# Four graphs through four layers on each core: some low parts moved to VectorE, W1 loaded in halves, the last stage of two graphs by tiles, new instruction orders

### What is the reference?

```python
# per graph: x (256, 256), adj (256, 256); every layer: x = layernorm(x + layer(x, adj))
def L0(x, adj):                        # hypergraph convolution, twice
    H = (adj != 0); w = adj[0]
    conv = lambda x, W, b: Dn * (H @ (Be * (H.T @ (x @ W.T)))) + b   # Dn = 1/(H@w), Be = 1/H.sum(0)
    h = layer_norm(relu(conv(x, W1, b1)), gamma, beta)               # 512 features
    return conv(h, W2, b2) + x
def L1(x, adj):                        # three graph convolutions
    x = relu(adj @ (x @ W1) + b1); x = relu(adj @ (x @ W2) + b2)
    return adj @ (x @ W3) + b3
def L2(x, adj):
    agg = (adj @ x) / max(adj.sum(-1), 1e-6)
    return relu(concat([x, agg]) @ W.T)
def L3(x, adj):                        # attention over nodes
    s = (x @ w) @ a; A = s[:, None] + s[None, :]
    A = exp(leaky(tanh(A / 8) * 8, 0.1)) * adj
    A = A / A.sum(-1) * adj.sum(-1)
    return A @ x @ w
```

### What does the change do?

- Ten low parts move from POOL to DVE: `x1l` of graphs 0, 2, 3, `Vl/1`, `aTl/2`, `hTl1/3`, `X2l` of 0 and 2, `X1l/3`, `Al/3`.
- The shift of LayerNorms 1 to 3 was two POOL instructions (minus the mean, then times the scale); now it is one on DVE.
- W1 is loaded, rounded and split in two halves.
- For graphs 1 and 3 (`LATE`) the two tiles of R lie in two PSUM banks, and rounding, split, products with w, last aggregation, root and output go tile by tile; both output tiles are made by DVE.
- The idle products after the first two steps of PE (`ones`) go from 5 to 3, and all five orders are new: adj of graph 1 is loaded first, and all four `K` products stand ahead of the first `U`.

```diff
+LATE = (1, 3)
 FIRST_PRODUCTS = 10
-IDLE_PRODUCTS = 5
+IDLE_PRODUCTS = 3
...
 ORDER_SP = """
-    adj/0 x/0 adj/2 adj/1 W1 b1 x/2 adj/3 W2 x/3 x/1 vectors WT C2 h_away/0 C3 h_home/0 w C1 h_away/1 h_away/2
-    h_home/1 h_home/2 h_away/3 h_home/3 store1/0 store1/2 store0/2 store1/1 store0/0 store0/1 store1/3 store0/3
+    adj/1 adj/0 x/0 adj/3 W1b adj/2 W1a b1 x/1 x/3 x/2 W2 vectors h_away/0 C1 WT h_home/0 h_away/2 h_away/1 C2
+    h_home/2 h_home/1 w C3 h_away/3 h_home/3 store0/0 store1/2 store0/2 store1/1 store0/1 store1/0 store0/3 store1/3
 """
 ORDER_PE = """
-    Ka/0 K/0 ones Ka/2 K/2 Z/0 Ka/1 K/1 U1a/0 U1/0 U0/0 sums hT0/0 Ka/3 K/3 Z/2 sumsT Z/1 U1a/2 U1a/1 U1/1 U0/1 U1/2 U0/2
-    hT0/1 Z/3 Pa/0 Pm/0 Pb/0 hT0/2 U1a/3 U1/3 U0/3 ya/0 y/0 Pa/1 Pm/1 Pb/1 Pa/2 hT0/3 Pm/2 Pb/2 Z1a/0 Z1/0 ya/1
...
-    agga/3 agg/3 s_row/1 Oa/0 O1/0 Ra/2 R/2 O0/0 s_row/3 Oa/2 O1/2 O0/2 Ra/1 R/1 Oa/1 O1/1 O0/1 Ra/3 R/3 Oa/3 O1/3
-    O0/3
+    Ka/1 K/1 Ka/0 K/0 ones Ka/3 K/3 Z/0 Ka/2 K/2 U1a/0 U1/0 U0/0 Z/1 hT0/0 sums Z/2 sumsT U1a/1 U1/1 U1a/2 U0/1 U1/2
+    U0/2 Z/3 hT0/2 hT0/1 Pa/0 Pm/0 Pb/0 U1a/3 U1/3 U0/3 ya/0 y/0 Pa/2 Pm/2 Pb/2 hT0/3 Pa/1 Pm/1 Pb/1 ya/2 y/2 Z1a/0
...
+    agga/3 agg/3 s_row/1 Oa/0 O1/0 Ra/2 R/2 O0/0 s_row/3 Oa/2 O1/2 O0/2 Ra/1 R0/1 R1/1 O0/1 O1/1 Ra/3 R0/3 R1/3 O0/3
+    O1/3
 """
 ORDER_SC = """
-    xh/0 BHl/0 Kh/0 BHl/2 aTh/1 W1h BHl/1 Zh/0 aTh/0 Kh/1 Kh/2 xh/2 BHl/3 h1/0 h0/0 xh/1 aTh/3 xh/3 Kh/3 Zh/2 aTh/2
...
-    leaky/2 Rh/0 x3h/2 exp/2 x3/1 Ah/2 tanh/1 leaky/1 x3h/1 exp/1 Rh/2 x3/3 Ah/1 tanh/3 leaky/3 x3h/3 exp/3 Rh/1
-    Ah/3 Rh/3 out0/2 out0/0 out0/1 out0/3
+    aTh/1 BHl/1 xh/0 BHl/0 Kh/1 Kh/0 BHl/3 W1h1 aTh/3 W1h0 BHl/2 Zh/0 xh/1 Kh/2 xh/3 Kh/3 aTh/0 xh/2 h1/0 h0/0
...
+    tanh/2 leaky/2 x3h/2 exp/2 Rh/0 Ah/2 x3/1 tanh/1 leaky/1 x3h/1 exp/1 Rh/2 x3/3 Ah/1 tanh/3 leaky/3 x3h/3 Rh0/1
+    Rh1/1 exp/3 Ah/3 Rh0/3 Rh1/3 out0/2 out0/0
 """
 ORDER_DV = """
-    HT/0 Be/0 BHh/0 HT/2 Be/2 BHh/2 dmax/0 drec/0 Dn/0 Kl/0 HT/1 Be/1 BHh/1 W1l gh Zl/0 HT/3 Be/3 dmax/2 Upre1/0
...
-    qinv0/0 q1/0 q0/0 t4_1/0 t4_0/0 bn4_1/0 bn4_0/0 aggr4/0 qinv1/2 qinv0/2 q1/2 q0/2 t4_1/2 t4_0/2 A/3 Rl/1 bn4_1/2
-    bn4_0/2 aggr4/2 qinv1/1 qinv0/1 q1/1 q0/1 t4_1/1 t4_0/1 bn4_1/1 bn4_0/1 nb4/0 aggr4/1 Rl/3 out1/0 nb4/1 out1/1
-    nb4/2 out1/2 qinv1/3 qinv0/3 q1/3 q0/3 t4_1/3 t4_0/3 bn4_1/3 bn4_0/3 aggr4/3 nb4/3 out1/3
+    HT/1 Be/1 BHh/1 HT/0 Be/0 BHh/0 HT/3 Be/3 BHh/3 dmax/0 drec/0 Dn/0 Kl/0 HT/2 dmax/1 Be/2 BHh/2 W1l1 W1l0 drec/1
...
+    bnh/1 hTl0/1 Upre1/3 aggrh/1 t1/0 Upre0/3 bn1/0 aggr1/0 V/2 hB1/3 nb1/0 bnh/3 hTl0/3 aggrh/3 x1l/0 V/1 t1/2
+    Z1l/0 bn1/2 aggr1/2 Vl/1 aTl/2 hTl1/3 nb1/2 t1/1 bn1/1 aggr1/1 x1l/2 V/3 S2l/0 nb1/1 wsub Z1l/2 va t1/3 bn1/3
+    aggr1/3 X2l/0 vrow Z1l/1 S3l/0 nb1/3 x1l/3 S2l/2 S2l/1 vsum degc/0 t2/0 bn2/0 aggr2/0 X2l/2 Z1l/3 nb2/0 S3l/2
...
+    t4_0/2 bn4_1/2 Rl0/1 Rl1/1 nb4/0 A/3 bn4_0/2 out1/0 qinv0/1 aggr4/2 Al/3 qinv1/1 q0/1 q1/1 t4_0/1 t4_1/1 nb4/2
+    Rl0/3 Rl1/3 bn4_0/1 bn4_1/1 aggr4_0/1 out1/2 aggr4_1/1 out0/1 qinv0/3 out1/1 qinv1/3 q0/3 q1/3 t4_0/3 t4_1/3
+    bn4_0/3 bn4_1/3 aggr4_0/3 aggr4_1/3 out0/3 out1/3
 """
 ORDER_GP = """
-    Bel/0 w_colh/0 w_coll/0 xl/0 Bel/2 w_colh/2 w_coll/2 Bel/1 w_colh/1 w_coll/1 xl/2 Bel/3 w_colh/3 w_coll/3 aTl/1
...
-    rs3/0 nb3/0 s8/0 x2l/1 rs2/3 nb2/3 x3l/0 x2l/3 rs3/2 nb3/2 s8/2 Al/0 rs3/1 nb3/1 s8/1 x3l/2 Al/2 rs3/3 nb3/3
-    s8/3 x3l/1 Al/1 x3l/3 Al/3 rs4/2 rs4/0 rs4/1 rs4/3
+    Bel/1 w_colh/1 w_coll/1 Bel/0 w_colh/0 w_coll/0 xl/0 Bel/3 w_colh/3 w_coll/3 Bel/2 w_colh/2 w_coll/2 xl/1 xl/3
+    xl/2 xb/0 aTl/1 xb/1 rsh/0 hTl1/0 aTl/0 C1l Vl/0 rsh/2 hTl1/2 rsh/1 hTl1/1 rs1/0 Vl/2 xb/2 rsh/3 xb/3 C2l C3l
+    rs1/2 X1l/0 x1b/2 rs1/1 Vl/3 x1l/1 WTl rs1/3 X1l/2 aTl/3 X1l/1 x1b/0 rs2/0 X2l/1 x2l/0 rs2/2 x1b/1 rs2/1 X2l/3
+    x2l/2 rs3/0 s8/0 x1b/3 x2l/1 wl rs2/3 x3l/0 x2l/3 rs3/2 s8/2 Al/0 rs3/1 s8/1 x3l/2 Al/2 rs3/3 s8/3 x3l/1 Al/1
+    rs4/0 x3l/3 rs4/2 rs4_0/1 rs4_1/1 rs4_0/3 rs4_1/3
 """
...
+        R_ = [[ps[q][:, m, 0:N] if q in LATE else bank[q][0][:, m, :] for m in range(T)] for q in range(LANES)]
...
-                weights_split("W1")
+                weights_split("W1a")
                 pe.wait_ge(*after("Zh", q))
-                product([(1, ps[q][:, 1, :], True, True)], op[q], W1p, T, FH, passes=LEFT_HIGH,
+                product([(1, ps[q][:, 1, :], True, True)], op[q], W1p, [0], FH, passes=LEFT_HIGH, stop=False)
+                weights_split("W1b")
+                product([(1, ps[q][:, 1, :], True, True)], op[q], W1p, [1], FH, passes=LEFT_HIGH, start=False,
                         stop=False).then_inc(pe_done[q], 1)
...
+            def mixed(q, tiles, passes, start=True, stop=True):
+
+                for m in tiles:
                     for i, j in passes:
                         for k in range(T):
                             last = nc.tensor.matmul(
-                                bank[q][0][:, m, :], x3_left[m][q][i][:, k, :], AP_[q][j][:, k, :],
-                                start=start and m == 0 and (i, j) == passes[0] and k == 0,
-                                stop=stop and m == T - 1 and (i, j) == passes[-1] and k == T - 1)
+                                R_[q][m], x3_left[m][q][i][:, k, :], AP_[q][j][:, k, :],
+                                start=start and (m == 0 or q in LATE) and (i, j) == passes[0] and k == 0,
+                                stop=stop and (m == T - 1 or q in LATE) and (i, j) == passes[-1] and k == T - 1)
...
+            def r_tile_end(m):
+
+                def step(q):
+                    pe.wait_ge(*after("Al", q))
+                    mixed(q, (m,), RIGHT_LOW, start=False).then_inc(pe_done[q], 1)
+                return step
+
+            def late_out_first(q):
+
+                weights_split("w")
+                pe.wait_ge(sum_column_set, 1)
+                first = banks(q)[:1]
+                pe.wait_ge(*after("Rl0", q))
+                product(first, op[q], wp, [0], F + 2, stop=False)
+                pe.wait_ge(*after("Rh1", q))
+                product(first, op[q], wp, [1], F + 2, passes=LEFT_HIGH, start=False, stop=False)
+                pe.wait_ge(*after("Rl1", q))
+                product(first, op[q], wp, [1], F + 2, passes=LEFT_LOW, start=False).then_inc(pe_done[q], 1)
+
+            def late_out_second(q):
+
+                pe.wait_ge(*after("Rl1", q))
+                product(banks(q)[1:], op[q], wp, T, F + 2).then_inc(pe_done[q], 1)
...
+            def r_high(m):
+
+                def step(q):
+                    act.wait_ge(*after(f"R{m}", q))
+                    nc.scalar.activation(op[q][0][:, m, :], R_[q][m], ACT.Copy).then_inc(sc_done[q], 1)
+                return step
...
+            def weight_low(name, low, raw, high):
+
+                def step():
+                    dve.wait_ge(high_set[name], 1)
+                    less(low, raw, high).then_inc(low_set[name], 1)
+                return step
...
+            def rows_low(high):
+
+                def step(q):
+                    dve.wait_ge(*after(high, q))
+                    less(rows[q][1][:, :, 0:F], cur[q][:, :, :], rows[q][0][:, :, 0:F]).then_inc(dv_done[q], 1)
+                return step
...
+            def w1_low(k, name):
+
+                def step():
+                    dve.wait_ge(high_set[name], 1)
+                    nc.vector.tensor_tensor(W1p[1][:, k, :], raw_W1[:, k, :], f32(W1p[0][:, k, :]), ALU.subtract)\
+                        .then_inc(low_set[name], 1)
+                return step
...
+            def shift(n):
+
+                def step(q):
+                    dve.wait_ge(*after(f"rs{n}", q))
+                    nc.vector.scalar_tensor_tensor(col(q, NB), mv(q)[:, :, 0], -1.0, col(q, RS), ALU.mult, ALU.mult)\
+                        .then_inc(dv_done[q], 1)
...
+            def r_low(m):
+
+                def step(q):
+                    dve.wait_ge(*after(f"Rh{m}", q))
+                    nc.vector.tensor_tensor(op[q][1][:, m, :], R_[q][m], f32(op[q][0][:, m, :]), ALU.subtract)\
+                        .then_inc(dv_done[q], 1)
+                return step
...
+            def tile_aggregate(t):
+
+                def step(q):
+                    own(q, f"bn4_{t}")
+                    nc.vector.bn_aggr(mv(q)[:, t, :], st(q, WHOLE)[:, t, :]).then_inc(dv_done[q], 1)
+                return step
+
+            def tile_out(t):
+
+                def step(q):
+                    dve.wait_ge(*after(f"rs4_{t}" if q in LATE else "rs4", q))
+                    nc.vector.tensor_scalar(hid[q][:, t, :], tmp[q][:, t, :], mv(q)[:, t, 0:1], col(q, RS)[:, t:t + 1],
+                                            ALU.subtract, ALU.mult).then_inc(dv_done[q], 1)
+                return step
...
-                    if aggr in ("aggr1", "aggr2", "aggr3"):
-                        nc.gpsimd.tensor_tensor(col(q, NB), mv(q)[:, :, 0], minus_one[:, :], ALU.mult)
                     nc.gpsimd.tensor_tensor(col(q, RS), mv(q)[:, :, 1], minus_half[:, :], ALU.pow)\
```

(80 more changed lines are left out.)

53 lines of the change are left out of this document (20 added, 33 removed).

### What did one profiled run look like?

One profiled execution on the slowest core, in us unless ns is written; L12 is line 12 of the kernel. 1 busy time (PEld: TensorE's weight loads), 2 busy tenths in 40 slices (PEclk: granted clock), 3 DMA queues, 4 the chain that ended last, 5 costly groups with the idle time before them and its releaser, 6 DMA issues.

```text
span 128.8 us, 2583 instructions; the slowest of 8 cores (127.6 to 128.8 us)
## 1 busy us (share of the span) xinstructions
PE 117.1 (91%) x892; PEld 111.7 (87%) x892; DVE 93.6 (73%) x282; ACT 88.2 (68%) x173; POOL 90.3 (70%) x137
## 2 busy tenths in 40 slices
PE   6787999999999999989999999999999999997700
PEld 6676899789999999989999999999999999877600
DVE  0586999998999896943721282794888588898971
ACT  4465859719354935479797278979979899993241
POOL 5331175999488999897599999949706748967420
PEclk9999999999999999999999999999999999999997
DMA  3979974542260230000000000000000000000063
GB/s 92 239 191 363 324 263 121 136 156 81 86 161 1 81 81 8 0 0 0 0 5 0 0 0 5 3 0 0 0 5 0 0 0 0 3 5 0 3 213 113
DMA packets 6301, 8.82 MB, mean 68 GB/s; under 512 B 528, under 2 KB 3600, under 8 KB 6288
## 3 DMA queue, kind: packets, MB, share of 16 engines
q1 hardware_dynamic: 6288, 8.66, 21.8%
HBM read 6.56 MB, written 2.10 MB: 67 GB/s over the span
## 4 chain that ended last, share of the span: by engine, by line
PE 30%; POOL 29%; DVE 12%; ACT 10%; issue 7%; DMA 7%; SPq 1%; POOLq 1%; DVEq 0%
PE ps L324 22%; POOL op_low L1140 9%; DMA raw_W<-in_W_columns_dram 7%; POOL small L1219 5%; POOL tmp L1210 4%; POOL rows_low L1140 4%; DVE stats L946 2%; PE ps L450 2%; PE ps L540 2%; DVE tmp L987 2%; DVE tmp L1060 2%; POOL WT_low L1140 2%; ACT cur L630 2%; ACT op_high L656 1%; DVE op_low L917 1%
## 5 line engine op out<-in xcount | busy, mean ns | idle before, releaser
L1140 POOL TENSOR_TENSOR rows_low<-cur,rows_high 128x512 fp32r<-128x512 f32 x16 | 19.1, 1195 | 9.4 <-ACT rows_high L643 5.5
L917 DVE TENSOR_TENSOR op_low<-ps,op_high 128x512 fp32r<-128x512 f32 x20 | 13.6, 682 | 13.0 <-ACT op_high L686 12.9
L1140 POOL TENSOR_TENSOR op_low<-hid,op_high 128x512 fp32r<-128x512 f32 x12 | 15.9, 1328 | 4.2 <-ACT op_high L656 4.2
L1219 POOL TENSOR_TENSOR small<-small,minus_half 128x2 f32<-128x2 f32 x20 | 13.8, 692 | 4.2 <-DVE small L1076 4.2
L686 ACT ACTIVATE op_high<-ps 128x512 fp32r<-128x512 f32 x20 | 11.8, 588 | 7.0 <-PE ps L324 4.3
L630 ACT ACTIVATE cur<-tmp,small 128x256 f32<-128x256 f32 x16 | 8.7, 593 | 1.5 <-POOL small L1227 1.4
L711 ACT ACTIVATE hid<-ps,raw_W 128x256 f32<-128x256 f32 x16 | 6.7, 472 | 4.4 <-PE ps L324 4.4
L656 ACT ACTIVATE op_high<-hid 128x512 fp32r<-128x512 f32 x12 | 7.6, 632 | 0.7 <-DVE hid L978 0.4
L720 ACT ACTIVATE hid<-hid 128x512 f32<-128x512 f32 x8 | 5.0, 627 | 4.1 <-DVE hid L926 2.2
L649 ACT ACTIVATE rows_high<-cur 128x512 fp32r<-128x512 f32 x12 | 7.6, 630 | 0.3
L1218 POOL TENSOR_TENSOR small<-small,minus_one 128x2 f32<-128x2 f32 x12 | 2.4, 201 | 7.2 <-DVE small L955 7.0
(11 more groups left out here) (193 smaller groups left out, 425.1 us busy)
## 6 DMA issues: line engine op xcount, KB each, us to landing
adj<-in_adjT_dram SPq DMA_DIRECT2D x4, 256.0 KB, 5.5
cur<-in_x_dram SPq DMA_DIRECT2D x4, 256.0 KB, 9.5
h_blocks<-raw_W SPq DMA_DIRECT2D x4, 256.0 KB, 2.0
raw_W<-h_blocks SPq DMA_DIRECT2D x4, 256.0 KB, 3.4
out_dram<-hid SPq DMA_DIRECT2D x8, 128.0 KB, 1.8
raw_C<-in_C_dram SPq DMA_DIRECT2D x3, 256.0 KB, 5.0
raw_W<-in_W_columns_dram SPq DMA_DIRECT2D x1, 518.0 KB, 8.5
raw_W<-in_W2T_dram SPq DMA_DIRECT2D x1, 512.0 KB, 9.6
```

Source lines behind the costliest of these rows:

```text
L917: nc.vector.tensor_tensor(op[q][1][:, :, :], bank[q][0], f32(op[q][0][:, :, :]), ALU.subtract).then_inc(dv_done[q], 1)
L1140: return nc.gpsimd.tensor_tensor(dst, whole, f32(high), ALU.subtract)
L1219: nc.gpsimd.tensor_tensor(col(q, RS), mv(q)[:, :, 1], minus_half[:, :], ALU.pow)\
```

### How fast was the old version?

| | before |
|---|---|
| time, median of 3 runs (lowest to highest) | 131.37 us (131.31 to 132.74) |
| time of the profiled execution | 130.62 us |
| its span in the profile, slowest core (all cores) | 128.8 us (127.6 to 128.8) |
| granted TensorE clock, mean by core | 0.983 to 0.995 |
| busy: PE / DVE / ACT / POOL | 117.1 / 93.6 / 88.2 / 90.3 us |
| busy, 0 to 13 us: PE / DVE / ACT / POOL | 9.80 / 6.59 / 6.92 / 4.61 us |
| busy, 120 to 128.8 us: PE / DVE / ACT / POOL | 1.92 / 5.29 / 2.78 / 1.44 us |
| first product of the graphs starts | 5.84 us |
| chain that ended last, by engine | PE 30%, POOL 29%, DVE 12%, ACT 10%, issue 7%, DMA 7% |
| matmuls | 892 |
| op_low on POOL / on DVE, mean of one (128x512) | 1328 / 682 ns |
| loads: adj, x (256 KB each), W1 (518 KB), issue to landing | 5.5, 9.5, 8.5 us |

### What happened to the run time?

The kernel now needs 2.0% more time.

| | before | changed |
|---|---|---|
| time, median (lowest to highest) | 131.38 us (131.31 to 132.74), 4 runs | 134.1 us (133.65 to 134.87), 4 runs |
| ratio, 95% interval | | 1.0197 (1.014 to 1.0254) |
| span of the profile, slowest core (all cores) | 128.8 us (127.6 to 128.8) | 132.2 us (130.0 to 132.2) |
| busy: PE / DVE / ACT / POOL | 117.1 / 93.6 / 88.2 / 90.3 us | 119.3 / 110.1 / 88.0 / 77.9 us |
| chain that ended last | PE 30%, POOL 29%, DVE 12% | PE 44%, DVE 27%, DMA 11%, POOL 4% |

The account below looks back on a forecast made before the run. The prediction took TensorE to bound most of the kernel; gains of 0.3 (low parts and LayerNorm chains), 1.0 (start) and 0.5 us (end) sum to 1.8 us, from 131.4 to 129.6 us, range 127.9 to 131.3 us.

Parts of the forecast that it names:

- TensorE bounds most of the kernel; the low parts that leave GpSimd become slack, 0.3 us.: Saturated part: ten low parts off GpSimd and a shorter chain of each LayerNorm mostly become slack, gaining 0.3 us.
- The fourth product K goes into the idle start, and W1 comes in halves: 1.0 us.: Start: eight matmuls moved ahead of the first U gain 0.9 us, halved W1 rounding and split 0.1 us.
- The end gains 0.5 us.: Graph 3's end: Al on VectorE and overlapping tiles, less ScalarE's earlier rounding and another root, gain net 0.5 us.
- the second root: End of the kernel: an additional root on GpSimd, caused by the tiles, adds up to 0.69 us.
- The strongest way to the other side: VectorE stalls in strict order at 110 to 120 us and W1 lands a microsecond later: 131.9 us.

### Why the prediction missed

The prediction said 129.6 us, 1.8 us faster; measured were 134.1 us, 2.7 us slower and outside the range. **The main cause: GpSimd and VectorE hold each other up when VectorE's instruction takes two operands from SBUF, and the change put ten subtractions and twelve shifts of that kind on VectorE.** With only the instruction form of the shifts, of nine of the ten low parts and of the product of w and a altered, so that GpSimd doesn't hold them, each as long as the original when that meets no GpSimd instruction (when it is free), or longer (but for the product, 0.41 in place of 0.42 us for a half), at the same places in the same order, the kernel took 130.95 us: the ratio to the kernel before went from 1.0197 to 0.9983. With the shifts alone altered it was 1.0134, so about 0.6 points of the 2.1 went with the shifts (the intervals of these two overlap) and 1.5 with the low parts and that product. With the low parts altered and the product left as it was, the kernel took 134.05 us: the product then met GpSimd's longest instruction, and TensorE waited 2.2 us for it (ratio 1.0232). Two other forms of the low parts, with one operand from SBUF, were still held (0.42 us free and up to 1.54, 0.54 free and up to 1.58), and yet the kernel took 130.94 and 131.9 us, ratios 1.0022 and 1.0029. The subtraction was left out of the low parts in all of these but the one with the shifts alone, so they measure the cause and are no kernels to use. How much of it is VectorE being held, and how much GpSimd (its roots of two elements went from a mean of 848 to 700 ns in the run without holds), was not parted.

The level time is a sum of two things that don't belong together. Without the holds TensorE gains 1.6 us on the kernel before between 50 and 110 us, and this pays for the 1.5 us that it is further behind at 50 us, which no run gave back.

The Trainium skill has this in SBUF — State Buffer, section Who interferes with whom: a VectorE instruction with two SBUF inputs contends with a GpSimd instruction that reads SBUF, the ports that they share are an exclusive lock, and the order of issue decides which of the two blocks. The traces agree: a shift of two elements took 1.23 us and ended with GpSimd's subtraction, at 55.31 and 55.30 us. One pair shows no hold of VectorE: its subtraction that began at 53.41 us took its free 0.68 us, while a root ran on GpSimd from 52.89 to 54.04 us, 1.15 in place of 0.69 us. The same section says that `tensor_scalar` can take the shared ports as well, except in the form that writes out its accumulator. That too agrees: the plain form took 0.42 to 1.54 us for 128x512, the one with a row sum 0.37 to 0.42 us for each 128x256 beside GpSimd.

Step by step:

- **"TensorE bounds most of the kernel; the low parts that leave GpSimd become slack, 0.3 us."** The first half was right: relieving GpSimd could give only what TensorE lacked. The price was wrong. The 682 ns for a low part on VectorE came from rows whose whole operand lies in PSUM; the moved ones have both in SBUF. Ten of them took 11.1 us, the twelve shifts 571 ns each in place of about 150. Between 50 and 75 us TensorE ran 189 matmuls in place of 204. So this term was not 0.3 us gained but 1.2 us lost: from 50 to 110 us TensorE fell 2.9 us further behind, where the kernel before lost 1.7. Without the holds it lost 0.1 us there: the gain to be had was not 0.3 but 1.6 us, and the holds ate it and more.
- **"The fourth product K goes into the idle start, and W1 comes in halves: 1.0 us."** The eight matmuls did move ahead. But the first product with W1 (U) began at 14.1 us in place of 12.7 (means of the cores), and TensorE was 0.5 us further behind at 20 us, not 1.0 us less. The step that failed is the one that had W1 ready no later than before: on seven cores U began 0.1 us after the split of both halves ended, and VectorE began the split only behind its steps for the last adjacency matrix, 1.4 us after the first half was rounded and 0.4 us after the second. TensorE also begins with the half that is split second, so it could overlap with neither. On the slowest core the granted clock was also 0.50 from 9.5 to 13 us, and U waited for an earlier product of TensorE and its rounding. The prediction had no term for the clock.
- **"The end gains 0.5 us."** Half right. Without the tiles the new orders took 135.38 us, and their last matmul came at 125.2 us in place of 124.2, so the tiles gain about 0.9 us there. But after the last matmul the span goes on for 6.8 us in place of 6.5. The prediction had the second root for this, yet the run without the tiles, with one root, has the same 6.8 us. And with the holds gone TensorE lost as much after 110 us as before the change (3.3 us each), so against the kernel before the end gave nothing.
- **The strongest way to the other side** was named as VectorE stalling in its strict order between 110 and 120 us, at 131.9 us. The engine was right; the stretch, the reason and the size were not.

What stays open: even in the run without the holds TensorE was 10.2 us behind at 45 us, against 8.4 before. In the changed kernel the chain goes through the way of h to DRAM and back there, 2.62 and 5.20 us, with loads of C1 and WT queued between the two (in the kernel before the slowest core's way back took 3.1 and 3.7 us for the second and third graph), and the split of W2, two operands from SBUF, took 2.16 us in place of 1.36. Neither was tried, and no run tells what the low clock of single cores at the start adds to the time.

### What carries over to other kernels?

Before work is moved from GpSimd to VectorE, look where its operands lie: here the price from rows with an operand in PSUM (0.68 us) was wrong for instructions with both in SBUF (1.11 us), so take it from rows with the same operand memories while GpSimd runs. Then ask of every two-operand instruction on VectorE which GpSimd instruction it can meet; the cost is the rest of that one on top of its own length, so a tiny step on a chain (here the shift) is better written with one vector operand and a scalar column (two of 0.17 to 0.22 us, never held). And an engine named by the chain of waits is worth relieving only as far as the busiest engine has gaps there.

### What was not expected of the hardware?

- An instruction of 128x2 took 116 ns free and 1262 ns behind GpSimd. The holds go both ways: the root on GpSimd had a median of 0.70 us and a maximum of 1.24 us.
- One 128x512 `tensor_scalar` on VectorE is held too (0.42 free, 1.54 us at most), while 128x1 (0.17 to 0.22 us) and those with a row sum are not.
- Taking holds away made another one longer: in the run with row sums the product of w and a moved beside GpSimd's longest instruction, and one wait of TensorE of 2.2 us was followed, on five of the eight cores, by about three microseconds at a granted clock of 0.50.
